# Four cross attention layers: loops written out, and the next batch's values made in four parts

### What is the reference?

```python
ci = rms_norm(hidden_states, ln_post_cross_w)
cq = heads(ci @ cq_w, NH, CHD)            # NH = 16, CHD = 8
ckv = encoder_outputs @ ckv_w             # 8 x 1601 x 128 -> 8 x 1601 x 256
ck, cv = jnp.split(ckv, 2, axis=-1)
cctx = sdpa(heads(cq), heads(ck), heads(cv), causal=False)
hidden_states = hidden_states + cctx @ cdense_w
```

### What does the change do?

The loops over pairs of batches (projections, both cross attentions) become plain Python loops, so that every batch has instructions of its own and every wait a constant. In the first cross attention the values of batch b+1 are made in four parts of at most four tiles: three in the units g = 1, 2, 3 of batch b, the last (one tile) in unit g = 0 of batch b+1. Each part is made in step 3, right behind key chunk (0,1), in the first half of `m_ps[1]`, behind a wait for VectorE's read of chunk (0,0); ScalarE copies it in step 4, in one operation, and chunk (1,0) in step 5 waits for the copy. The load of the next context waits for the last part of the batch's values instead of the use of the batch before.

```diff
 def batches(eng, ahead, main):
     ahead(0, 0)
-    with eng.Fori(0, B // 2 - 1) as i:
-        ahead(i * 2 + 1, 1)
-        main(i * 2, 0)
-        ahead(i * 2 + 2, 0)
-        main(i * 2 + 1, 1)
-    ahead(B - 1, 1)
-    main(B - 2, 0)
-    main(B - 1, 1)
+    for b in range(B):
+        if b + 1 < B:
+            ahead(b + 1, (b + 1) % 2)
+        main(b, b % 2)
...
 def units(eng, per, ahead, step):
...
-    with eng.Fori(0, B // 2 - 1) as i:
-        batch(i * 2, 0)
-        batch(i * 2 + 1, 1)
-    batch(B - 2, 0)
-    batch(B - 1, 1, last=True)
+    for b in range(B):
+        batch(b, b % 2, last=b == B - 1)
...
 def cross_attention_0(nc, src, c, ph, early, ahead_, out_d):
...
-        k_at, v_at, shift_at = {2: (0, 0), 3: (0, 1), 5: (1, 0), 6: (1, 1)}, 4, 11
+        k_at, v_at, shift_at = {2: (0, 0), 3: (0, 1), 5: (1, 0), 6: (1, 1)}, 3, 11
+        V_TILES = [range(t, min(t + 4, KT)) for t in range(0, KT, 4)]
...
+        def value_part(u):
+            b, p, g, n = u
+            if g == 0:
+                return (b, 3) if b > 0 else None
+            return (b + 1, g - 1) if b + 1 < B else None
...
                 def load(b, p):
-                    counted(sp, probs_used, (b - 1) * NG * KT)
+                    if b > 1:
+                        sp.wait_ge(vp_ready, (b - 1) * 4 + PRIME)
...
+                def values(b, k):                      # ScalarE
+                    tiles = V_TILES[k]
+                    w = width(tiles[-1])
+                    act.wait_ge(vp_ready, b * 4 + k + 1 + PRIME)
+                    counted(act, probs_used, (b - 1) * NG * KT)
+                    nc.scalar.activation(
+                        v[0:w, b % 2, tiles[0]:tiles[-1] + 1, :, 0:CHD],
+                        m_ps[1][0:w, 0:len(tiles) * C].rearrange("p (t h d) -> p t h d", t=len(tiles), h=NH), ACT.Copy
+                    ).then_inc(cv_ready, 1)
...
-                    if nxt and nxt[2] == 0 and t == v_at + 1:
-                        values(nxt, 1)
+                    if t == v_at + 1 and value_part(u):
+                        values(*value_part(u))
...
-                def values_made(u, i):
-                    b, p, g, n = u
-                    for t in range(8 * i, min(8 * i + 8, KT)):
+                def values_made(b, k):                 # TensorE
+                    for t in V_TILES[k]:
                         w = width(t)
-                        last = nc.tensor.matmul(m_ps[V_SET[i]][0:w, t % 8 * C:(t % 8 + 1) * C], ct[:, p, t * P:t * P + w], wv[:],
+                        last = nc.tensor.matmul(m_ps[1][0:w, t % 4 * C:(t % 4 + 1) * C], ct[:, b % 2, t * P:t * P + w], wv[:],
                                                 start=True, stop=True)
                     last.then_inc(vp_ready, 1)
...
-                    elif i == 1 and nxt[2] == 0 and h == 0:
-                        pe.wait_ge(cv_ready, nxt[0] * 2 + 2 + PRIME)
-                    elif i == 1 and nxt[2]:
+                    elif i == 1 and h == 0 and value_part(u):
+                        made, k = value_part(u)
+                        pe.wait_ge(cv_ready, made * 4 + k + 1 + PRIME)
+                    elif i == 1:
                         pe.wait_ge(k_ready, after[3] * 4 + h + 1 + PRIME)
                     k_chunk(after, i, h)
+                    if (i, h) == k_at[v_at] and value_part(u):
+                        pe.wait_ge(k_ready, after[3] * 4 + 1 + PRIME)
+                        values_made(*value_part(u))
...
-                        if nxt and nxt[2] == 0 and t == v_at:
-                            pe.wait_ge(maxed, nxt[3] * NM + 11 + PRIME)
-                            values_made(nxt, 0)
-                            pe.wait_ge(k_ready, after[3] * 4 + 2 + PRIME)
-                            values_made(nxt, 1)
```

More of the change, by code:

```diff
@@ L248, in _ @@
             def _(sp):
[L249 to L252, removed]
+                for b in range(2, B):
+                    sp.wait_ge(x_free, b + 1)
+                    sp.dma_start(x[:, b % 2], src["x_t"][b]).then_inc(x_ready[b % 2], 16)
                 ahead_.wait_stored(sp, 0)
@@ L1037, in cross_attention_0 @@
         M_SET_AHEAD = tuple(q % 2 for q in range(NM))
-        K_SET, K_SET_AHEAD, V_SET, SHIFT_SET, SUM_SET = (1, 1), (0, 1), (0, 1), 1, 1
-        k_at, v_at, shift_at = {2: (0, 0), 3: (0, 1), 5: (1, 0), 6: (1, 1)}, 4, 11
+        K_SET, K_SET_AHEAD, SHIFT_SET, SUM_SET = (1, 1), (0, 1), 1, 1
+        k_at, v_at, shift_at = {2: (0, 0), 3: (0, 1), 5: (1, 0), 6: (1, 1)}, 3, 11
+        V_TILES = [range(t, min(t + 4, KT)) for t in range(0, KT, 4)]
         def tile(u, nxt, step):
@@ L1143, in k_half @@
                                          scale=c["low"][:, 4:5], bias=c["low"][:, 2:3]).then_inc(k_high_ready, 1)
-                def values(u, i):
-                    b, p, g, n = u
[L1147 to L1158, removed]
+                def values(b, k):
[7 more added lines that the diff above has]
+                    ).then_inc(cv_ready, 1)
                 def exponentials(of_tile, r):
@@ L1191, in beside @@
                         k_half(after, *k_at[t - 1])
-                    if nxt and nxt[2] == 0 and t == v_at + 1:
-                        values(nxt, 0)
                     if now:
@@ L1213, in ahead @@
                             k_half(u, i, h, K_SET_AHEAD)
[L1214 to L1217, removed]
+                    for k in range(4):
+                        act.wait_ge(vp_ready, k + 1 + PRIME)
+                        first_values(k).then_inc(cv_ready, 1)
                     for i in range(2):
@@ L1340, in k_chunk @@
                     nc.tensor.matmul(o, wk_lo[:, cols], c_hi[:, p, keys], start=False, stop=True).then_inc(kp_ready, 1)
-                def values_made(u, i):
-                    b, p, g, n = u
-                    for t in range(8 * i, min(8 * i + 8, KT)):
+                def values_made(b, k):
+                    for t in V_TILES[k]:
                         w = width(t)
-                        last = nc.tensor.matmul(m_ps[V_SET[i]][0:w, t % 8 * C:(t % 8 + 1) * C], ct[:, p, t * P:t * P + w], wv[:],
+                        last = nc.tensor.matmul(m_ps[1][0:w, t % 4 * C:(t % 4 + 1) * C], ct[:, b % 2, t * P:t * P + w], wv[:],
                                                 start=True, stop=True)
@@ L1386, in values @@
                     if t == 0:
-                        pe.wait_ge(cv_ready, (b + 1) * 2 + PRIME)
+                        pe.wait_ge(cv_ready, b * 4 + (3 if g == 0 else 4) + PRIME)
                         pe.wait_ge(av_copied, n + PRIME)
+                    if t == KT - 1 and g == 0:
+                        pe.wait_ge(cv_ready, b * 4 + 4 + PRIME)
                     for j in range(4):
@@ L1396, in max_item @@
                     n = nxt[3]
-                    if q == 11 and nxt[2] == 0:
-                        pe.wait_ge(cv_ready, nxt[0] * 2 + 1 + PRIME)
-                    elif q == 15 and after:
+                    if q == 15 and after:
                         pe.wait_ge(k_ready, after[3] * 4 + 4 + PRIME)
@@ L1415, in max_after_item, with key_item @@
                     maxima(after, q)
-                def key_item(nxt, after, i, h):
+                def key_item(u, nxt, after, i, h):
                     if i == 0 and h == 0:
                         pe.wait_ge(ln_ready, nxt[3] - 1 + PRIME)
-                    elif i == 1 and nxt[2] == 0 and h == 0:
-                        pe.wait_ge(cv_ready, nxt[0] * 2 + 2 + PRIME)
-                    elif i == 1 and nxt[2]:
+                    elif i == 1 and h == 0 and value_part(u):
+                        made, k = value_part(u)
+                        pe.wait_ge(cv_ready, made * 4 + k + 1 + PRIME)
+                    elif i == 1:
                         pe.wait_ge(k_ready, after[3] * 4 + h + 1 + PRIME)
                     k_chunk(after, i, h)
+                    if (i, h) == k_at[v_at] and value_part(u):
+                        pe.wait_ge(k_ready, after[3] * 4 + 1 + PRIME)
+                        values_made(*value_part(u))
                 def first_values(k):
@@ L1432, in first_values @@
                                                 start=True, stop=True)
-                    if k % 2:
-                        last.then_inc(vp_ready, 1)
+                    last.then_inc(vp_ready, 1)
                 def ahead(u):
@@ L1452, in ahead @@
                     shift(u)
-                    pe.wait_ge(cv_ready, 2 + PRIME)
+                    pe.wait_ge(cv_ready, 4 + PRIME)
                     scores(tile(u, None, 0))
@@ L1482, in step @@
                         if after and t in k_at:
-                            key_item(nxt, after, *k_at[t])
+                            key_item(u, nxt, after, *k_at[t])
                         for q in later[:first]:
```

### What did one profiled run look like?

One profiled execution on the slowest core, in us unless ns is written; L12 is line 12 of the kernel. 1 busy time (PEld: TensorE's weight loads), 2 busy tenths in 40 slices (PEclk: granted clock), 3 DMA queues, 4 the chain that ended last, 5 costly groups with the idle time before them and its releaser, 6 DMA issues. The chain is left out here.

```text
span 3546.5 us, 74028 instructions
## 1 busy us (share of the span) xinstructions
PE 3285.9 (93%) x25176; PEld 2373.6 (67%) x25176; DVE 1968.1 (55%) x3261; ACT 1833.2 (52%) x3374; POOL 1571.9 (44%) x1421
## 2 busy tenths in 40 slices
PE   7798799898999889998999999999999998999997
PEld 5655644444444378876777777777777776878886
DVE  4465577777777545545655556555555552114544
ACT  2254267676777623335656566556565663323342
POOL 3213022221122111114887788877887884014554
PEclk9899899999999999999999999999999999999998
DMA  4785300000000032221000101010001003210200
GB/s 121 176 125 111 101 7 16 19 16 19 16 18 26 18 131 112 102 93 52 17 32 14 33 14 35 14 33 14 32 29 46 13 15 130 85 67 1 100 7 12
DMA packets 74753, 179.38 MB, mean 51 GB/s; under 512 B 14721, under 2 KB 44929, under 8 KB 68481
## 3 DMA queue, kind: packets, MB, share of 16 engines
q1 hardware_dynamic: 70240, 161.81, 15.3%
q0 software_dynamic: 4128, 12.60, 1.4%
HBM read 115.09 MB, written 59.26 MB: 49 GB/s over the span
## 5 line engine op out<-in xcount | busy, mean ns | idle before, releaser
L1812 DVE TENSOR_REDUCE cross_partmax<-cross_r 128x1 f32<-128x400 f32 (+1 forms) x1024 | 541.9, 570 | 433.2 <-PE cross_r L1897 416.8
L1656 POOL TENSOR_TENSOR cross_acc<-cross_acc,cross_probs 128x512 f32<-128x512 f32 x448 | 573.8, 1281 | 70.0 <-ACT cross_probs L1721 33.4
L1256 DVE TENSOR_REDUCE cross_partmax<-cross_m 128x2 f32<-128x800 f32 (+1 forms) x512 | 497.1, 991 | 182.4 <-PE cross_m L1359 181.4
L1721 ACT ACTIVATE cross_probs<-cross_s,cross_bias 128x512 f32<-128x512 f32 x576 | 354.3, 686 | 355.0 <-PE cross_s L1927 339.0
L1167 ACT ACTIVATE cross_probs<-cross_s 128x512 f32<-128x512 f32 (+1 forms) x832 | 453.2, 595 | 148.4 <-PE cross_s L1379 147.9
L1656 POOL TENSOR_TENSOR cross_acc<-cross_acc,cross_w 128x512 f32<-128x512 f32 (+1 forms) x256 | 327.6, 1280 | 25.4 <-ACT cross_w L1721 1.0
L1106 POOL TENSOR_TENSOR cross_diag<-c_ident,cross_negmax 128x256 fp32r<-128x256 f32 x128 | 75.8, 613 | 495.4 <-DVE cross_negmax L1264 495.4
L1921 PE MATMUL cross_s<-cross_q_hi,cross_k_hi 64*128 64x256 f32 (+1 forms) x1664 | 257.5, 300 | 21.6 <-ACT cross_probs L1721 20.6
L1390 PE MATMUL cross_av<-cross_probs,cross_v 128*32 128x256 f32 (+1 forms) x3328 | 267.7, 393 | 10.1 <-ACT cross_probs L1167 8.7
L1940 PE MATMUL cross_av<-cross_probs,cross_v 128*64 128x256 f32 x2304 | 276.7, 385 | 0.0
L1359 PE MATMUL cross_m<-cross_ks,cross_qd 64*128 64x400 f32 (+1 forms) x1024 | 210.0, 415 | 43.5 <-DVE cross_partmax L1256 35.3
(11 more groups left out here) (304 smaller groups left out, 6891.6 us busy)
## 6 DMA issues: line engine op xcount, KB each, us to landing
d_masked_ctx<-tail_ctx_split SPq DMA_DIRECT2D x8, 1602.0 KB, 5.3
d_self_qk<-selfproj_qk_split POOLq DMA_DIRECT2D x32, 256.0 KB, 5.5
self_qs<-d_self_qk SPq DMA_DIRECT2D x64, 128.0 KB, 8.7
self_ks<-d_self_qk SPq DMA_DIRECT2D x64, 128.0 KB, 9.3
d_cross<-tail_pr SPq DMA_DIRECT2D x8, 1024.0 KB, 4.6
cross_qp<-d_cross SPq DMA_DIRECT2D x64, 128.0 KB, 2.3
d_cross<-cross_out SPq DMA_DIRECT2D x64, 128.0 KB, 1.8
tail_attn<-d_cross SPq DMA_DIRECT2D x8, 1024.0 KB, 5.4
```

The source lines that it names most:

```text
L1256: nc.vector.tensor_reduce(partmax[:, :, jt // 2, jt % 2, i:i + 1], m_pair(sets[q], w), AX.X, ALU.max).then_inc(maxed, 1)
L1656: nc.gpsimd.tensor_tensor(acc[0:w, g % 2], left, prob(t)[0:w], ALU.add).then_inc(added, 1)
L1721: nc.scalar.activation(prob(t)[0:w], src_, ACT.Exp, scale=XHD ** -0.5, bias=bias[0:w, p, t:t + 1]).then_inc(probs_ready, 1)
L1812: nc.vector.tensor_reduce(partmax[:, m, i:i + 1], r_ps[banks[q]][:, 0:KCH[i][1]], AX.X, ALU.max).then_inc(maxed, 1)
```

### What were the times without the change?

| | before |
|---|---|
| median of 3 runs | 3548.72 us (3547.68 to 3569.73) |
| profiled execution: its own time / span | 3548.34 us / 3546.5 us |
| TensorE (PE) matmuls busy | 3285.9 us (93%) |
| VectorE (DVE) busy | 1968.1 us (55%) |
| ScalarE (ACT) busy | 1833.2 us (52%) |
| GpSimd (POOL) busy | 1571.9 us (44%) |
| granted TensorE clock, mean | 0.972 |
| instructions executed | 74028 |

### What was predicted before the run?

TensorE was taken to bound both cross attentions, so what it waits for or cannot issue is lost. From 3548.3 us, −39 for the loops and +19 net for the values gave 3528 us, range 3508 to 3545.

### Faster or slower?

The kernel needs nearly the same time, 0.35% less.

| | before | after |
|---|---|---|
| median | 3552.76 us (20 runs, 3539.89 to 3569.73) | 3542.07 us (20 runs, 3522.89 to 3551.76) |
| ratio, 95% interval | | 0.9965 (0.9951 to 0.998) |
| profiled execution: its own time / span | 3548.34 / 3546.5 us | 3542.38 / 3540.6 us |
| TensorE matmuls busy | 3285.9 us | 3297.4 us |
| granted TensorE clock, mean | 0.972 | 0.973 |

The account below looks back on a forecast made before the run.

Parts of the forecast that it names:

- The loops: Both cross attentions: looped batches written out take the pace of the last two, 17.0 us less and 22.0 us less, −39 us.
- The new wait: First cross attention: TensorE idles 0.9 us ahead of each of 28 parts until VectorE has read the half bank, unhidden.
- The price of the wait: First cross attention: 0.9 us in each of 28 units making a part, whether four tiles or one, +25 us.
- The old gaps: First cross attention: TensorE's waits of 0.37 us ahead of the whole values and 0.53 us behind, seven times, go: −6 us.
- The way to the other side: First cross attention: ScalarE's copy also holds up TensorE at the third key chunk, +70 us instead of +25, about 3573 us.
- the projections at their old pace: Projections, whose loops are written out too: they keep their pace, with no gain or loss counted.

### Why was the prediction right, with one term too small and the clock left out?

The forecast was 3528 us, in a range of 3508 to 3545: the loops written out bring 39 us, making the values in parts costs 19 us net. Measured were 3542.07 us, a gain of 11 us (from 3552.76, the median of 20 runs) where 20 were forecast (from 3548.3, the profiled run). A unit in what follows is the work for four heads of one batch; the first cross attention has 32 of them, and 28 of them make a part of the values.

**The loops: right.** The step took the pace of the last two batches, which were written out already, as the pace of all. With the loops alone written out the kernel took 3511.25 us, ratio 0.9878 (0.9862 to 0.9895), that is 37 to 49 us less. In its trace the time from the first unit's copy to the last one fell from 758.0 to 743.6 us in the first cross attention and from 1301.9 to 1277.0 us in the second, together 39.3 us. That the sum met the forecast so closely is luck in part: 14.4 us stand against a forecast of 17, and 24.9 against 22. What went was the gap at the back edges (TensorE's "issue" waits before the scores and maxima, 7.9 and 6.8 us, fell to 1.1 and 1.3) and small waits for ScalarE's exponentials in the looped units (20.6 and 8.7 us, 2.0 together with the loops written out). In the second attention the two units at a back edge took 27.3 and 27.2 us and take 21.0 written out, so about half of that stage's gain is the back edges and half the slower pace between them.

**The new wait: right in place and count.** The step said that TensorE, coming to each part of the values, would wait 0.9 us for VectorE to read the key chunk whose half bank the part uses, 28 times. The trace has 28 waits of 0.89 us, 24.9 us in all. That it hides behind nothing was right too.

**The price of the wait: too small.** The term was 0.9 us a part, +25 us. With VectorE reading the chunk ahead of its maximum, so that the wait falls away and nothing else is changed, units fall from 25.35 to 24.2 us (23.5 from 24.6 for the small part): 1.1 us a part, 31 us. This is what the term should have held. The step counted from the start of the matmul that stood behind the key chunk in the old trace (1128.00) to the end of VectorE's read (1128.90). The last key matmul there:

```profile
1127.73 0.34 PE L1340 MATMUL cross_m<-cross_c_hi,cross_wk_lo 128*128 128x400 f32 x1
```

Three small pieces are missing from that count. A matmul of the values that need not wait starts 0.18 us after the start of the last key matmul, and not 0.27 as the matmul in the old trace, which is 0.09 us. From the end of VectorE's read to TensorE's start pass another 0.06 us, and the issue of the part took 0.09 us longer behind a wait. Together that is 1.14 us. That the profile shows 0.89 us of idle time, nearly the figure of the forecast, is no proof of the price: this idle time counts from the modelled end of the matmul before, while from start to start the wait made 1.23 us out of 0.18, 1.05 us lost. With the part made one group of matmuls later, so that 0.57 us of other work stands in the wait, the unit fell by 0.57 us to 24.78 and the kernel by 21 us (16.4 of them in the first cross attention), which shows from another side that the wait is what costs. "TensorE: Matmul & The Clock Gate" of the Trainium skill, section "Step-by-step: what each phase is for", says that the drain of one matmul overlaps the fill of the next, so that a stream of them is spaced more closely than a single one lasts; the 0.18 us pitch beside durations of 0.35 us, whose ends are modelled, agrees.

**The old gaps: right.** The step put 6 us on the two waits that the whole values had cost each batch. With the loops written out in both kernels, and the wait for VectorE gone, four parts instead of whole values bring 96.2 against 97.1 us a batch, 6 us in seven batches. The way to the other side that the prediction named, ScalarE's copy holding up TensorE at the third key chunk, did not come about: the seven waits for that copy, 3.6 us, are gone and no other took their place. The medians, 3504.14 against 3511.25 us, differ by 7 us, but four runs each, from 3494 to 3511 and from 3506 to 3516, don't show that by themselves.

**What the forecast left out: the clock, and the time ahead of the first attention.** The sum of the steps with the right price is −39 − 6 + 31 = −14 us. The two traces of the changed kernel and before differ by 5.9 us, which splits so: +10.1 us in the first cross attention, −26.6 in the second, +17.3 between them, −6.7 ahead of the first unit's copy and behind the last. The forecast had the projections at their old pace; the first copy came 1.4 to 6.1 us earlier in the kernels without loops. That the total still lay in the range is luck in part, as this and the gain of the second attention covered some of the +17.3. These go with TensorE at 1.2 GHz. The work of that stretch is the same in all these kernels, and in six traces it took 432.3, 439.8, 440.9, 441.6, 449.5 and 449.6 us at mean granted clocks of 0.95, 0.93, 0.93, 0.93, 0.91 and 0.91; the first is the kernel before, the last two the changed kernel. After a wait of 9.6 to 9.7 us for the weights of the second attention, which all have, the clock was back after some 6 us of work before, and after more than 40 us in the changed kernel, in both of its traces. From the end of that wait to the first unit's copy the changed kernel took 71.8 us, the one before 59.2, the others between 63.5 and 67.6. Two units of the first attention also held some 3 us at 1.2 GHz and took 1.5 us more each. The other kernels have such units as well, so these don't belong to the wait. The 20 runs of the changed kernel go from 3522.89 us at a mean clock of 0.978 to 3551.76 us at 0.967, a spread larger than the whole effect. Whether the long stretch belongs to this kernel's timing or to chance isn't settled: two traces of one kernel show it, no run takes it away alone.

The main cause of the outcome: writing out the loops brought about 41 us (3552.76 to 3511.25), and making the values in parts took about 31 us of them back (3511.25 to 3542.07). By the traces 24.5 us of the loss lie in the first cross attention (743.6 to 768.1), where each of the 28 parts waits for VectorE's read of the half bank it is written to, 31 us, and the old gaps give 6 back. Another 9.8 lie in the stretch between the attentions (439.8 to 449.6), with the clock at 1.2 GHz for longer, and why it stays there is open; the rest of the trace is some 8 us shorter, and the profiled run with the loops alone written out was the slowest of its four. With VectorE's read put first, so that the wait alone goes, the kernel takes 3504.14 us.

### What carries over to other kernels?

Where part of a loop's work is written out already, its pace in the trace prices the unrolling of the rest, here to within 3 us in each of two stages. When work is moved, look up which bank it lands in and what the reader of that bank does first: here one swap of two VectorE operations gave back all that the move had cost (38 us against 31), and placing the part one group of matmuls later gave back two thirds (21 us). And count a wait on TensorE from start to start of its matmuls, against the pitch that they have where nothing waits; the idle time shown fell short of it, here 0.89 us against 1.1 us a unit.

### What did the runs show of the hardware?

- After TensorE had been idle for 9.6 to 9.7 us the granted clock stayed at 0.50 (1.2 GHz) for very different times: until about 6 us after work began in the kernel before, for some 17 us with the loops alone written out, for about 27 us with the part made one group of matmuls later, for about 30 us with VectorE's read put first, and for more than 40 us in the changed kernel, though TensorE was busy for 37.49 us of the 40 from 1612 to 1652. From the end of the wait to the first copy of the second attention that cost up to 12.6 us (71.8 against 59.2).
- A loop's back edge left TensorE idle for 3.29 and 3.49 us in the first cross attention. The clock then fell to 0.50 for some 3 us, after TensorE had taken up work again. The end of the first gap, and 2 us behind it (stretch, length, busy us of PE with count, granted clock, DMA share, GB/s):

```profile
652.76 0.61 PE L1379 MATMUL cross_s<-cross_qd,cross_ks 64*128 64x512 f32 x2 [3.29 <-issue]
```

```profile
654.00:656.00 2.00, 2.00 (x13) 0.50 0.75 205
```

- Units of looped code took 23.6 to 23.8 us and the same units written out 23.3, with the same matmuls: 0.45 us a unit with no back edge in it. The executed instructions fell from 74028 to 65453 with the whole change.
